# Attention scores from two float32r parts on two halves of TensorE's rows, with the row maximum taken over two PSUM banks at once

### What does this kernel compute?

```python
B, T, D = x.shape                       # 2, 512, 256
Q, K = rope(h @ Wq.T + bq), rope(h @ Wk.T + bk)      # HQ = 32, HKV = 8, HD = 8
scores = einsum('bhqd,bhkd->bhqk', Q, repeat(K, 4)) / sqrt(HD)
attn = einsum('bhqk,bhkd->bhqd', softmax(scores), repeat(V, 4))
x = x + ga * (attn @ Wo.T + bo)
x = x + gb * moe(layernorm(x) * (1 + cb) + sb)       # top-1 gate, 8 experts, 256 -> 1024 -> 256
```

### What does the change do?

Queries and keys are split into two parts, a float32r one (written through a rounding copy) and the rest, held as four-byte words: four products, 32 rows. With a row of zeros the maximum contracts 33 rows, with two shift rows the exponential 35. Two heads stand side by side, one from partition 0 and one from partition 64, and the keys are loaded for both. A maximum is taken of two heads with one VectorE instruction over two adjacent banks (a pair); there are two pairs in turn. A quarter's order becomes score 0, pair 0, score 1, values, score 2, pair 1, score 3. The values stand where they stood, in one piece behind two score matmuls. The maxima are transposed as float32. The split takes two instructions fewer for each tile, the loads of a group are four instead of two, and the arrays that only the beginning needs move into the room of the experts' weights.

```diff
-    PARTS = 3
+    PARTS = 2
     COMBOS = PARTS * PARTS
     ROWS = COMBOS * HD
-    SHIFT_ROW = 96
-    BROWS = SHIFT_ROW + 2
+    ZERO_ROW = ROWS
+    SHIFT_ROW = ZERO_ROW + 1
+    BROWS = SHIFT_ROW + PARTS
+    HALVES = 2
+    PAIRS = G // HALVES
+    BASE = [P // HALVES * h for h in range(HALVES)]
...
-    qx_dram = nc.dram_tensor("qx_scratch", (B * HQ, HD * COMBOS, T), BF16, kind="Internal").ap()
-    kx_dram = nc.dram_tensor("kx_scratch", (NG, HD * COMBOS, T), BF16, kind="Internal").ap()
+    qx_dram = nc.dram_tensor("qx_scratch", (B * HQ, ROWS, T), F32, kind="Internal").ap()
+    kx_dram = nc.dram_tensor("kx_scratch", (NG, ROWS, T), F32, kind="Internal").ap()
...
-        bank = [ctx.enter_context(nc.psum_tensor(f"bank{i}", [P, 512], F32)) for i in range(8)]
-        max_bank, exp_bank, o_bank, tr_bank = bank[0:4], bank[4:6], bank[6], bank[7]
+        max_pair = [ctx.enter_context(nc.psum_tensor(f"max_pair{i}", [P, HALVES, 512], F32)) for i in range(PAIRS)]
+        bank = [max_pair[i // HALVES][:, i % HALVES, :] for i in range(PAIRS * HALVES)]
+        bank += [ctx.enter_context(nc.psum_tensor(f"bank{i}", [P, 512], F32)) for i in range(4, 8)]
+        exp_bank, o_bank, tr_bank = bank[4:6], bank[6], bank[7]
...
             def load_group(g, u):
-                sp.dma_start(kx[0:ROWS, u, :], kx_dram[g]).then_inc(qk_in[u], 16)
-                sp.dma_start(qx[0:ROWS, u, :, :],
-                             qx_dram[bass.ds(g * G, G)].rearrange("i r t -> r i t")).then_inc(qk_in[u], 16)
+                for h in range(HALVES):
+                    sp.dma_start(kx[BASE[h]:BASE[h] + ROWS, u, :], kx_dram[g]).then_inc(qk_in[u], 16)
+                    sp.dma_start(qx[BASE[h]:BASE[h] + ROWS, u, :, :],
+                                 qx_dram[bass.ds(g * G, G)].rearrange("(i h) r t -> h r i t", h=HALVES)[h]
+                                 ).then_inc(qk_in[u], 16)
...
-                link(nc.vector.tensor_tensor(sum_w, sum_w, turned_w, ALU.add))
-                nc.vector.tensor_copy(part[0:r, 0, :], sum_w).then_inc(split_by_dve, 1)
+                link(nc.vector.tensor_tensor(lo, lo, turned_w, ALU.add))
+                nc.vector.tensor_copy(hi.bitcast(F32R), lo).then_inc(split_by_dve, 1)
                 dve.wait_ge(split_by_dve, PARTS * n + 1)
-                link(nc.vector.tensor_tensor(sum_w, sum_w, part[0:r, 0, :], ALU.subtract))
-                nc.vector.tensor_copy(part[0:r, 1, :], sum_w).then_inc(split_by_dve, 1)
-                dve.wait_ge(split_by_dve, PARTS * n + 2)
-                nc.vector.tensor_tensor(part[0:r, 2, :], sum_w, part[0:r, 1, :],
-                                        ALU.subtract).then_inc(split_by_dve, 1)
+                nc.vector.tensor_tensor(lo, lo, hi, ALU.subtract).then_inc(split_by_dve, 1)
...
-                nc.vector.tensor_reduce(negmax[:, buf, col:col + 1], max_bank[i][:], AX_X, ALU.max,
+                nc.vector.tensor_reduce(negmax[:, buf, :, i, j], max_pair[i][:], AX_X, ALU.max,
                                         negate=True).then_inc(max_done, 1)
...
                 if free is not None:
                     pe.wait_ge(max_done, free)
-                nc.tensor.matmul(max_bank[i][:], qx[0:SHIFT_ROW, slot, i, j * P:(j + 1) * P],
-                                 kx[0:SHIFT_ROW, slot, :], start=True, stop=True).then_inc(a_done, 1)
+                for h in range(HALVES):
+                    rows_h = slice(BASE[h], BASE[h] + SHIFT_ROW)
+                    last = nc.tensor.matmul(max_pair[i][:, h, :],
+                                            qx[rows_h, slot, i, j * P:(j + 1) * P].bitcast(F32R),
+                                            kx[rows_h, slot, :].bitcast(F32R), start=True, stop=True)
+                last.then_inc(a_done, 1)
 
             def exp_scores(slot, j, i, free):
 
                 if free is not None:
                     pe.wait_ge(exp_done, free)
-                nc.tensor.matmul(exp_bank[i % 2][:], kx[0:BROWS, slot, j * P:(j + 1) * P],
-                                 qx[0:BROWS, slot, i, :], start=True, stop=True).then_inc(b_done, 1)
+                rows_h = slice(BASE[i % HALVES], BASE[i % HALVES] + BROWS)
+                nc.tensor.matmul(exp_bank[i % 2][:], kx[rows_h, slot, j * P:(j + 1) * P].bitcast(F32R),
+                                 qx[rows_h, slot, i // HALVES, :].bitcast(F32R),
+                                 start=True, stop=True).then_inc(b_done, 1)
...
             def transpose_max():
-                nc.tensor.transpose(tr_bank[0:2 * G * TB, 0:P // 2].bitcast(BF16),
-                                    negparts[:].rearrange("p a n -> p (a n)"), ident_h[:]).then_inc(negT_done, 1)
+                nc.tensor.transpose(tr_bank[0:PARTS * G * TB, 0:P],
+                                    negparts[:].rearrange("p h a i j -> p (h a i j)"), ident[:]
+                                    ).then_inc(negT_done, 1)
...
                     def for_max(i):
                         if take:
-                            max_scores(mslot, jj, i, 16 * (g + ahead) + 4 * jj + i - 3)
+                            max_scores(mslot, jj, i, PAIRS * (TB * (g + ahead) + jj) + i - 1)
...
+                    if j == 0:
+                        pe.wait_ge(shift_in[slot], 16 * HALVES * (it + (1 + v) // 4 + 1))
+                    for_exp(0)
                     for_max(0)
-                    for_max(1)
-                    if j == 0:
-                        pe.wait_ge(shift_in[slot], 16 * (it + (1 + v) // 4 + 1))
-                    for_exp(0)
-                    for_max(2)
                     for_exp(1)
...
                     for_exp(2)
-                    for_max(3)
+                    for_max(1)
                     for_exp(3)
```

More of the change, by code:

```diff
@@ L6 @@
 F32 = mybir.dt.float32
+F32R = mybir.dt.float32r
 BF16 = mybir.dt.bfloat16
@@ L81, in adaln_attention_moe_kernel @@
         pbuf = sb("probs", [P, 2 * G * T], F32)
-        qx = sb("qx", [P, SLOTS, G, T], BF16)
-        kx = sb("kx", [P, SLOTS, T], BF16)
+        attn_at = -(-nc.sbuf_base // 32) * 32
+        qx_words, kx_words = SLOTS * PAIRS * T, SLOTS * T
+        sb("qk_arena", [P, qx_words + kx_words], F32)
+        qx = nc.alloc_sbuf_tensor_at("sb_qx", [P, SLOTS, PAIRS, T], F32, offset=attn_at)
+        kx = nc.alloc_sbuf_tensor_at("sb_kx", [P, SLOTS, T], F32, offset=attn_at + 4 * qx_words)
+        late = nc.alloc_sbuf_tensor_at("sb_late", [P, qx_words + kx_words], F32, offset=attn_at)
         xres = sb("x", [P, NT, D], F32)
@@ L89, in adaln_attention_moe_kernel @@
         osb = sb("o_sbuf", [P, T], F32)
-        wo_sb = sb("wo", [P, DC, D], F32)
         wo_ga = sb("wo_ga", [P, B, DC, D], F32)
@@ L93, in adaln_attention_moe_kernel @@
         wg_sb = sb("w_gate", [P, DC, E], F32)
-        bo_sb = sb("bo", [P, D], F32)
-        bv_sb = sb("bv", [P, HKV * HD], F32)
         bkq_sb = sb("bkq", [P, B_TILES], F32)
         ident = sb("ident", [P, P], F32)
-        ident_h = sb("ident_h", [P, P], BF16)
         before = sb("before", [P, P], BF16)
@@ L109, in adaln_attention_moe_kernel @@
         minus_half = sb("minus_half", [P, NT], F32)
-        negmax = sb("negmax", [P, 2, G * TB], F32)
-        negparts = sb("negparts", [P, 2, G * TB], BF16)
-        shift_rows = sb("shift_rows", [2 * G * TB, 2, P], BF16)
+        negmax = sb("negmax", [P, 2, HALVES, PAIRS, TB], F32)
+        negparts = sb("negparts", [P, HALVES, PARTS, PAIRS, TB], F32)
+        shift_rows = sb("shift_rows", [PARTS * G * TB, 2, P], F32)
         rden = sb("rden", [P, TB, G], F32)
@@ L120, in adaln_attention_moe_kernel @@
         ga_bo = sb("ga_bo", [P, B, D], F32)
-        zeros_row = sb("zeros_row", [P, D + TAGS], F32)
+        zeros_row = wbuf[:, 2 * E * CHUNK - (D + TAGS):]
         token_of = sb("token_of", [P, E], I32)
@@ L137, in adaln_attention_moe_kernel @@
         at[0] = 8 * CHUNK
-        b0_words = [[early(T) for _ in range(3)] for _ in range(3)]
-        b0_parts = [early(PARTS * T // 2).bitcast(BF16).rearrange("p (a t) -> p a t", a=PARTS)
-                    for _ in range(3)]
+        b0_words = [[early(T) for _ in range(2)] for _ in range(3)]
+        b0_parts = [early(PARTS * T).rearrange("p (a t) -> p a t", a=PARTS) for _ in range(3)]
         assert at[0] >= 9 * CHUNK
-        b1_words = [[early(T) for _ in range(3)] for _ in range(3)]
-        b1_parts = [early(PARTS * T // 2).bitcast(BF16).rearrange("p (a t) -> p a t", a=PARTS)
-                    for _ in range(3)]
+        b1_words = [[early(T) for _ in range(2)] for _ in range(3)]
+        b1_parts = [early(PARTS * T).rearrange("p (a t) -> p a t", a=PARTS) for _ in range(3)]
         cos_sb, sin_sb, rot_sb = early(T), early(T), early(P)
         mod_pair = early(4 * D)[0:B]
+        wo_sb = early(DC * D).rearrange("p (c n) -> p c n", c=DC)
+        bo_sb, bv_sb = early(D), early(HKV * HD)
+        early_end = at[0]
         tile_words, tile_parts = b0_words + b1_words, b0_parts + b1_parts
@@ L160, in adaln_attention_moe_kernel @@
```

(129 more changed lines are left out.)

### Where does the old version spend its time?

The page is one execution under the profiler, slowest core; times in us unless marked ns, Lnnn a source line. Parts: engine busy times, 40 slices in busy tenths (PEclk is TensorE's granted clock), DMA queues, the critical chain, the costliest instruction groups (busy, mean ns, idle before and its releaser), DMA issues.

```text
span 335.1 us, 5763 instructions
## 1 busy us (share of the span) xinstructions
PE 315.1 (94%) x1775; PEld 148.5 (44%) x1775; DVE 240.3 (72%) x541; ACT 171.1 (51%) x312; POOL 97.8 (29%) x107
## 2 busy tenths in 40 slices
PE   8899998999999999999999999999997799999991
PEld 4344332322232322332332333225363689999990
DVE  6696999889899899889989989873758603322331
ACT  1124346776786777777777687677620032211110
POOL 5206499174999100000000000000103742322231
PEclk9999999999999999999999999999999999999998
DMA  7748418886153554154145133310304149110100
GB/s 229 254 113 271 104 44 221 281 250 184 61 173 118 180 170 136 38 167 147 52 141 170 50 120 126 94 36 1 127 0 141 50 129 304 53 46 31 33 26 26
DMA packets 27820, 41.01 MB, mean 122 GB/s; under 512 B 3301, under 2 KB 22725, under 8 KB 27674
## 3 DMA queue, kind: packets, MB, share of 16 engines
q1 hardware_dynamic: 25642, 33.44, 31.8%
q0 software_dynamic: 2160, 7.35, 7.4%
HBM read 29.88 MB, written 11.18 MB: 123 GB/s over the span
## 4 chain that ended last, share of the span: by engine, by line
PE 82%; DVE 8%; issue 3%; POOL 3%; DMA 2%; ACT 1%; POOLq 0%; DVEq 0%; ACTq 0%
PE bank L1079 18%; PE bank L1086 17%; PE bank L1072 14%; PE bank L1343 9%; PE bank L1358 8%; DVE sb_negmax L724 4%; PE bank L998 3%; PE bank L1096 2%; DMA sb_qx<-sb_shift_rows 2%; PE bank L1014 1%; PE bank L1304 1%; PE bank L1020 1%; PE bank L1006 1%; PE bank L1110 1%; POOL routed_scratch L486 1%
## 5 line engine op out<-in xcount | busy, mean ns | idle before, releaser
L724 DVE TENSOR_REDUCE sb_negmax<-bank 128x1 f32<-128x512 f32 x256 | 159.8, 679 | 17.5 <-PE bank L1072 17.1
L585 ACT ACTIVATE sb_probs<-bank 128x512 f32<-128x512 f32 x256 | 139.0, 595 | 48.6 <-PE bank L1079 46.1
L1079 PE MATMUL bank<-sb_qx,sb_kx 98*128 98x512 bf16 x256 | 96.9, 385 | 2.1 <-ACT sb_probs L585 1.0
L1072 PE MATMUL bank<-sb_kx,sb_qx 96*128 96x512 bf16 x256 | 85.7, 379 | 0.5 <-DVE sb_negmax L724 0.2
L1079 PEld LDWEIGHTS bank<-sb_qx,sb_kx 98*128 98x128 bf16 x256 | 24.3, 97 | 103.3 <-ACT sb_probs L585 92.3
L1086 PE MATMUL bank<-sb_probs,sb_vs 128*9 128x512 f32 x512 | 67.3, 594 | 0.0
L477 POOL TENSOR_TENSOR sb_rstd<-sb_rstd,sb_minus_half 128x4 f32<-128x4 f32 x2 | 2.1, 1028 | 143.9 <-DVE sb_rstd L662 143.9
L1072 PEld LDWEIGHTS bank<-sb_kx,sb_qx 96*128 96x128 bf16 x256 | 24.7, 98 | 21.3 <-DVE sb_negmax L724 4.4
L623 ACT ACTIVATE sb_qx<-bank 128x512 f32<-128x512 f32 x16 | 9.6, 597 | 41.1 <-PE bank L1343 41.1
L1343 PE MATMUL bank<-sb_attn,sb_experts 128*128 128x128 f32 x256 | 29.8, 275 | 0.6 <-DVE sb_attn L923 0.6
L1343 PEld LDWEIGHTS bank<-sb_attn,sb_experts 128*128 128x128 f32 x256 | 29.5, 192 | 1.0 <-issue 0.7
(11 more groups left out here) (150 smaller groups left out, 279.9 us busy)
## 6 DMA issues: line engine op xcount, KB each, us to landing
sb_experts<-w_in SPq DMA_DIRECT2D x16, 1024.0 KB, 5.5
sb_qx<-qx_scratch SPq DMA_DIRECT2D x16, 288.0 KB
qx_scratch<-sb_experts POOLq DMA_DIRECT2D x3, 576.0 KB, 4.9
sb_kx<-kx_scratch SPq DMA_DIRECT2D x16, 72.0 KB
qx_scratch<-sb_experts SPq DMA_DIRECT2D x1, 1152.0 KB, 6.6
qx_scratch<-sb_experts POOLq DMA_DIRECT2D x1, 1152.0 KB, 8.8
routed_scratch<-sb_zeros_row POOLq DMA_DIRECT2D x1, 1040.0 KB, 6.0
sb_probs<-routed_scratch SPq DMA_DIRECT2D x8, 130.0 KB, 2.2
```

Source lines behind the costliest of these rows:

```text
L585: nc.scalar.activation(probs[:, j % 2, i, :], exp_bank[i % 2][:], ACT.Exp, scale=SCALE).then_inc(exp_done, 1)
L724: nc.vector.tensor_reduce(negmax[:, buf, col:col + 1], max_bank[i][:], AX_X, ALU.max, negate=True).then_inc(max_done, 1)
L1072: nc.tensor.matmul(max_bank[i][:], qx[0:SHIFT_ROW, slot, i, j * P:(j + 1) * P], kx[0:SHIFT_ROW, slot, :], start=True, stop=True).then_inc( ...
L1079: nc.tensor.matmul(exp_bank[i % 2][:], kx[0:BROWS, slot, j * P:(j + 1) * P], qx[0:BROWS, slot, i, :], start=True, stop=True).then_inc(b_do ...
```

### How fast was the old version?

| | before |
|---|---|
| time, median of 3 runs | 338.24 us (337.43 to 339.15) |
| span of the profiled execution | 335.1 us |
| TensorE matmul busy | 315.1 us (94%) |
| VectorE busy | 240.3 us (72%) |
| ScalarE busy | 171.1 us (51%) |
| GpSimd busy | 97.8 us (29%) |
| chain that ended last | PE 82%, DVE 8% |
| of it, lines of scores and values | L1079 18%, L1086 17%, L1072 14% |

### Faster or slower?

Change in run time: +34.2%.

| | before | changed |
|---|---|---|
| time, median | 338.19 us (337.43 to 339.15) | 453.65 us (453.16 to 453.92) |
| ratio | | 1.342 [1.339, 1.345] |
| span of the profiled execution | 335.1 us | 451.4 us |
| first score matmul for the exponentials starts | 45.6 us | 51.7 us |
| last one starts | 243.1 us | 358.8 us |

What follows compares the result with a forecast made beforehand. The loop through ScalarE, 2.89 us a quarter, was taken to bound attention, VectorE's reductions the start. 338.2 us, minus 2 at the start, plus 3.5 for slower weight loads, gave about 339.5 us, range 330 to 354.

Steps and rivals of the forecast that it cites:

- theory A: For the run issuing max pairs twice: rows at work times their streaming time set TensorE's granted clock; 360 to 430 us.
- The forecast's slow side: Attention quarters: float32r columns take twice as long or two heads do not overlap; 0.2 us or more a quarter.
- the loop through ScalarE: Attention quarter: exponential, second score matmul, values, third score matmul, two exponentials take 2.89 us; freeing TensorE buys next to nothing.
- Float32r's latency in the loop: Score matmuls' four-byte weights load more slowly, twice a quarter in the loop: 2 to 6 us over 64 quarters.
- The start: 24 VectorE reductions of 1,024 columns, about 1.21 us each, bound it: 16.3 us become 14.5, a gain of 2 us.

### Why was the prediction wrong?

The forecast was a loss of 1 us, within a range of 330 to 354 us; the kernel lost 115.5 us.

**The main cause: TensorE's granted clock.** The kernel before runs its attention at 1.00. The changed kernel falls to 0.50 between 52 and 53 us, with its first score matmuls, and stays there, but for short returns, until about 346 us; the loop's last score matmul starts at 358.8 us. Widening the same float32r matmuls from 33 and 35 rows to 62 and 64, with zeros alone, brought the clock back to 1.00 and the time from 453.65 to 363.95 us: 89.7 of 115.5 us are the clock's. To hold it down took both the type and the rows. Bfloat16 matmuls on the same 33 and 35 rows, side by side and in the same order, lost the clock for two stretches only (364.2 us), as the old kernel did in one stretch with so few rows (353.4 us), each in a single execution; float32r on 62 and 64 rows kept it but for some 3 us near 60 us. TensorE was not idle: 23.6 of 25 us busy at 0.50, and 25.00 of 25.00 in the worst stretch of the old kernel with few rows. Streaming more float32r columns on few rows, every max pair twice, raised the loop's mean clock from 0.53 to 0.62 and gained no time (453.99 us). That rise fits theory A in so far as the time in which matmuls stream counts for something; that a busy TensorE is enough for the full clock is contradicted by the busy times at 0.50, beside 21.0 of 25 us at 1.00 with 62 and 64 rows. What the matmuls are counts. How the chip counts float32r and rows against each other stays open.

**The step that failed** is the prediction's view of what TensorE's matmuls are worth: it weighed their columns, their weight loads and their waits, took the clock of the trace before as given, and had no rival in which the clock moves. The runs showed instead a clock of 0.50 in the loop, worth 89.7 us. The forecast's slow side (351 us and up) came from float32r columns that take twice as long or heads that do not overlap. Neither holds at full clock. With 62 and 64 rows the chain of waits reads (start us, us; L1097 is a score matmul for the exponentials, L1087 a max matmul, L1105 the values; a few lines down in bfloat16 they are L1099, L1089 and L1107):

```profile
159.43 0.44 PE bank L1097
159.87 0.02 issue
159.89 0.61 ACT sb_probs L602
160.50 0.04 issue
160.54 0.49 PE bank L1097
161.04 0.24 PE max_pair L1087 x2
161.27 0.26 PE bank L1097
161.53 1.02 PE bank L1105 x8
```

The chain puts 0.24 us down to the two max matmuls, 512 columns each; in bfloat16 it puts 0.22 us to such a pair (at 214.43 us), and in the kernel before 0.22 us to one of them (at 219.77 us). Float32r did not double the time of the columns: from the score matmul at 160.54 us to the next at 161.03 us it is 0.49 us, with two max matmuls between, and as much from 214.04 to 214.53 us in bfloat16. And matmuls on different halves of the rows do run side by side. In float32r with 62 and 64 rows the first max matmul starts 0.01 us behind the score matmul of the other half; in the kernel before, the one behind a score matmul starts 0.22 us after it (219.38 us in the earlier trace rows). The rows of the two, first with 62 and 64 rows:

```profile
159.36 0.49 PE L1097 MATMUL bank<-sb_qx,sb_kx 64*128 64x512 f32 x1
159.37 0.72 PE L1087 MATMUL max_pair<-sb_kx,sb_qx 62*128 62x512 f32 x2
```

```profile
219.60 0.38 PE L1072 MATMUL bank<-sb_kx,sb_qx 96*128 96x512 bf16 x1
```

**What held: the loop through ScalarE.** The prediction said that last exponential, second score matmul, values, third score matmul and two exponentials set a quarter, so that relief for TensorE buys nothing. In the changed kernel with bfloat16 parts, where the clock is full, a plain quarter takes 2.86 us against 2.89 before, although a pair of max matmuls now takes 0.22 us of the chain, as one did before:

```profile
211.98 1.05 PE L1107 MATMUL bank<-sb_probs,sb_vs 128*9 128x512 f32 x8
212.96 0.39 PE L1099 MATMUL bank<-sb_qx,sb_kx 35*128 35x512 bf16 x1
212.97 0.60 PE L1089 MATMUL max_pair<-sb_kx,sb_qx 33*128 33x512 bf16 x2
213.19 0.38 PE L1099 MATMUL bank<-sb_qx,sb_kx 35*128 35x512 bf16 x1
214.04 0.39 PE L1099 MATMUL bank<-sb_qx,sb_kx 35*128 35x512 bf16 x1 [0.47 <-ACT sb_probs L604]
214.14 0.50 PE L1089 MATMUL max_pair<-sb_kx,sb_qx 33*128 33x512 bf16 x2
214.53 0.39 PE L1099 MATMUL bank<-sb_qx,sb_kx 35*128 35x512 bf16 x1
214.84 1.04 PE L1107 MATMUL bank<-sb_probs,sb_vs 128*9 128x512 f32 x8
```

The wait of 0.47 us for ScalarE is the freed time; nobody could use it. The same loop is why the clock hurt so much: the values in it went from 0.98 to 1.82 us.

**The terms that were mis-sized**, read at full clock. The loss at full clock is 26 us (363.95 with 62 and 64 rows against 338.29), not 1 (338.2 - 2 + 3.5 is 339.7, where the forecast has 339.5):

- Float32r's latency in the loop: forecast 0.03 to 0.1 us a quarter, measured 0.21 (3.07 us in float32r on 62 and 64 rows from one block of values to the next, 158.39 to 161.46, against 2.86 in bfloat16; against the 2.89 of the kernel before it is 0.18). A score matmul lasts 0.49 us instead of 0.39 behind the values, and the second one is 0.43 us ahead of the values instead of 0.31; its weight load takes 185 ns on average against 97. In 64 quarters that is 13 us.
- A wait for VectorE once a group (four quarters), put at nothing: the prediction took the reductions for hidden by mean load (2.4 us in 2.89). The transpose of a group's maxima stands ahead of the values, and the pair's long reduction now ends just before it. With 62 and 64 rows:

```profile
154.66 0.18 DVE L746 CAST sb_negparts<-sb_negmax 128x16 fp32r<-128x16 f32 x1
154.87 0.17 DVE L748 TENSOR_TENSOR sb_negparts<-sb_negmax,sb_negparts 128x16 f32<-128x16 f32 x1
...
155.10 0.28 PE L1110 MATMUL bank<-sb_ident,sb_negparts 128*32 128x128 f32 x1 [0.30 <-DVE sb_negparts L748]
```

  That quarter takes 3.42 us in bfloat16 where a plain one takes 2.86 (205.71 to 209.13); before, it took 2.88. About 0.5 us a group, 8 to 9 us over 16 groups. No run changed this wait alone; it is read from these rows.
- The start: forecast 2 us gained, measured 6.1 lost (first score matmul at 51.7 instead of 45.6 us). The reductions are as cheap as forecast (1,225 ns against 1.21 us; by 679 and 1,225 ns for 512 and 1,024 columns 133 ns are fixed, an estimate, where the prediction took 145 without a row that shows it). But the zero rows of the queries are now cleared on GpSimd while VectorE normalises. VectorE's and GpSimd's first lines, before and after:

```profile
8.89 1.38 DVE L667 TENSOR_SCALAR sb_probs<-sb_x,sb_meanvar,sb_rstd 128x256 f32<-128x256 f32 x4 [1.24 <-POOL sb_rstd L399]
```

```profile
8.63 4.64 DVE L683 TENSOR_SCALAR sb_probs<-sb_x,sb_meanvar,sb_rstd 128x256 f32<-128x256 f32 x4 [1.24 <-POOL sb_rstd L416]
...
8.66 3.50 POOL L419 MEMSET sb_qx<- 1x4096 f32 x1
```

  Four instructions of some 410 ns took 4.64 us beside a memset of 3.50 us; one of them lasted 3.68 us. That the memset held it up is the author's reading of these times. TensorE waits 1.95 us for the first rows, and its clock is 0.50 from 9 to 18 us, where it was 1.00 before. The first max matmul starts 5.7 us late (33.8 instead of 28.1 us). From it to the first score matmul for the exponentials, where the gain of 2 us was forecast, it takes 17.9 us instead of 17.5: a cast and a copy of VectorE took 1.02 and 1.25 us instead of 0.17 each, and each ended within 0.05 us of a GpSimd instruction (45.71 and 47.08 us). None of this was tried alone.

The three terms make about 27 us by these rows (13, 8.5 and, with 62 and 64 rows, 5.6 for the start), and the medians differ by 26. As a check, the loop with 62 and 64 rows took 218.4 us (51.2 to 269.6) against 197.5, 20.9 more.

### What carries over to other kernels?

Before matmuls are made narrower in rows or moved to another type, treat TensorE's granted clock as part of the change: look at it first in the profile after, by stretches, and ask in the prediction what a fall to 0.5 would cost each piece of TensorE on the path. If it fell while the engine is busy, pad the contraction with rows of zeros as a test: it took one line here, added no column, and gave 90 us back. And where a loop through another engine sets the pace, less work on TensorE buys next to nothing (2.86 us a quarter in bfloat16 against 2.89), while what is added to a matmul's latency is paid every round (0.21 us in each of 64 quarters, 13 us).

### What did the runs show of the hardware?

- Float32r matmuls of 33 and 35 rows held the granted clock at 0.50 to 0.57 in every 25 us from 50 to 350 us, with TensorE busy 22.6 to 24.3 of 25 us; with 62 and 64 rows, the added ones zero, it was 1.00 from 75 us to the end of the loop (269.6 us), with TensorE busy 20.6 to 21.1 of 25 us up to 250 us.
- Bfloat16 matmuls of the same 33 and 35 rows, in the old kernel, ran at either level in one execution: 0.50 from 50 to 76 us with TensorE busy all the time, later 1.00 for more than 100 us with the same code.
- In the changed kernel the clock returned near 117 us for about 4 us (values at 120.54 us in 1.45 us instead of 1.89) and fell again before 122.
- A float32r weight load took 185 ns where the bfloat16 one took 97; the matmul behind it lasted 0.49 us instead of 0.39.
- The chain of waits had 0.24 us for two float32r max matmuls of 512 columns on the two halves of the array's rows, into two banks (62 rows), and 0.22 us for two in bfloat16 (33 rows) as for one in the kernel before (96 rows).
- A max matmul started 0.01 us behind the score matmul of the other half, in float32r at 159.37 us and in bfloat16 at 212.97 us; in the kernel before it started 0.22 us behind it, at 219.60 us.
